# Layer 3 attention: fewer mask products on TensorE, the rest of the causal mask as zeros written by GpSimd

## The edit

The corner of the flips is 128 keys by 128 queries. Before, four products per head and corner (of 32, 64, 96 and 128 columns) put the large negative number on every later key. After, one product of 128 columns puts it on the keys of later groups of four keys; the keys of the query's own group that lie behind it keep their exponentials, and GpSimd then writes zeros over every later key in the exponentials. The mix waits for GpSimd. It moves from odd ticks (j = 3, 5, ..., and 1 of the next batch) to even ticks (j = 4, 6, ..., and 0 and 2 of the next batch), and the copy of its result on ScalarE moves by one tick.

```diff
-                    pe.wait_ge(veiled, 8)
-                for part in range(4):
-                    w = 32 * (part + 1)
-                    for c, a, e in regions(quad):
-                        for r in (2 * half, 2 * half + 1):
-                            ins = nc.tensor.matmul(flip_ps[u % 2][:, r % 2, a:a + w], one[rows(r), part, :], veil[rows(r), part, 0:w],
-                                                   start=False, stop=True, skip_group_check=True)
+                    pe.wait_ge(veiled, 12)
+                for c, a, e in regions(quad):
+                    for r in (2 * half, 2 * half + 1):
+                        ins = nc.tensor.matmul(flip_ps[u % 2][:, r % 2, a:a + P], four[rows(r), :], veil[rows(r), :],
+                                               start=False, stop=True, skip_group_check=True)
                 ins.then_inc(flipped, 1)
...
-                pe.wait_ge(expd, n * TICKS + 2 * quad + 2)
+                pe.wait_ge(masked, n * TICKS + 2 * quad + 2)
...
-                    if j % 2 == 1 and j >= 3 and 0 <= n < NB:
-                        mix(n, (j - 3) // 2)
-                    if j == 1 and 0 <= n - 1 < NB:
-                        mix(n - 1, TICKS // 2 - 1)
+                    if j % 2 == 0 and j >= 4 and 0 <= n < NB:
+                        mix(n, (j - 4) // 2)
+                    if j in (0, 2) and 0 <= n - 1 < NB:
+                        mix(n - 1, TICKS // 2 - 2 + j // 2)
...
-                    if j == 2 and 0 <= n - 1 < NB:
+                    if j == 3 and 0 <= n - 1 < NB:
                         copy_mixed(n - 1, 3)
-                    if j in (8, 14, 20) and 0 <= n < NB:
-                        copy_mixed(n, (j - 8) // 6)
+                    if j in (9, 15, 21) and 0 <= n < NB:
+                        copy_mixed(n, (j - 9) // 6)
...
+            def mask(n, j):
+                u = n * TICKS + j
+                pool.wait_ge(expd, u + 1)
+                for c, a, e in regions(j % 6 // 2):
+                    corner = p[:, u % P_RING, :, a:a + P]
+                    ins = nc.gpsimd.affine_select(out=corner, in_=corner, compare_op=ALU.is_ge, fill=0.0, base=0,
+                                                  pattern=[[0, 2], [1, P]], channel_multiplier=-1)
+                ins.then_inc(masked, 1)
...
             for n in ROUNDS:
                 for j in range(TICKS):
+                    if 0 <= n < NB:
+                        mask(n, j)
```

More of the change, by code:

```diff
@@ L2185, in alibi_attention_block @@
         hide = st.sb("hide", [P, P], BF16)
-        one, veil = st.sb("one", [P, 4, P], BF16), st.sb("veil", [P, 4, P], BF16)
+        four, veil = st.sb("four", [P, P], BF16), st.sb("veil", [P, P], BF16)
         top, split = st.sb("top", [P, TPS, HEADS]), st.sb("split", [P, TPS, 2, HEADS])
@@ L2193, in alibi_attention_block @@
         ones_cleared, ones_laid, hide_laid, later_laid = (st.sem(n) for n in ("ones_cleared", "ones_laid", "hide_laid", "later_laid"))
-        cleared, veiled = st.sem("cleared"), st.sem("veiled")
+        cleared, veiled, masked = st.sem("cleared"), st.sem("veiled"), st.sem("masked")
         odd_made, odd_taken = st.sem("odd_made"), st.sem("odd_taken")
@@ L2510, in _ @@
             nc.gpsimd.memset(v_aug[:].rearrange("p e t h c -> p (e t h) c")[:, :, W:W + 1], 1.0).then_inc(ones_laid, 1)
-            nc.gpsimd.memset(one[:], 0.0).then_inc(cleared, 1)
+            nc.gpsimd.memset(four[:], 1.0).then_inc(cleared, 1)
             nc.gpsimd.memset(veil[:], 0.0).then_inc(cleared, 1)
@@ L2514, in _ @@
             for r in range(4):
-                nc.gpsimd.affine_select(out=one[rows(r)], in_=one[rows(r)], compare_op=ALU.not_equal, fill=1.0, base=0,
-                                        pattern=[[-32, 4], [1, P]], channel_multiplier=-1).then_inc(veiled, 1)
+                nc.gpsimd.affine_select(out=four[rows(r)], in_=four[rows(r)], compare_op=ALU.is_ge, fill=0.0, base=0,
+                                        pattern=[[1, P]], channel_multiplier=-4).then_inc(veiled, 1)
                 nc.gpsimd.affine_select(out=veil[rows(r)], in_=veil[rows(r)], compare_op=ALU.is_ge, fill=LOWEST, base=0,
-                                        pattern=[[-32, 4], [1, P]], channel_multiplier=-1).then_inc(veiled, 1)
+                                        pattern=[[1, P]], channel_multiplier=-4).then_inc(veiled, 1)
             pool.wait_ge(veiled, 8)
+            for r in range(4):
+                nc.gpsimd.affine_select(out=four[rows(r)], in_=four[rows(r)], compare_op=ALU.is_ge, fill=0.0, base=3,
+                                        pattern=[[-1, P]], channel_multiplier=4).then_inc(veiled, 1)
+            pool.wait_ge(veiled, 12)
             for n in ROUNDS:
                 for j in range(TICKS):
+                    if 0 <= n < NB:
+                        mask(n, j)
                     if j == 2 and 1 <= n + 2 < NB:
```

## The program it belongs to

```python
rel = jnp.abs(pos[:, None] - pos[None, :])
bias = -slopes[:, None, None] * rel[None, :, :]
causal = pos[:, None] >= pos[None, :]
bias = jnp.where(causal[None, :, :], bias, -jnp.inf)
...
scores = jnp.einsum('bhqd,bhkd->bhqk', q, k) * scale
scores = scores + _alibi_bias_causal(l, scores.dtype)[None]
attn = jax.nn.softmax(scores, axis=-1)
out = jnp.einsum('bhqk,bhkd->bhqd', attn, v)
```

## The kernel as it stood

| what | value |
|---|---|
| time, median of 3 runs | 2194.92 us (2179.55 to 2199.51) |
| span of the profiled execution | 2183.0 us |
| TensorE matmul busy, whole span | 1841.4 us (84%) |
| VectorE busy, whole span | 1349.2 us (62%) |
| ScalarE busy, whole span | 1205.7 us (55%) |
| GpSimd busy, whole span | 467.5 us (21%) |
| first and last mask product (L2244) | 1784.5 and 2101.0 us |
| mask products | 2048, median 198 ns of one |
| exponentials (L2357) | 192, 1785.3 to 2101.3 us |

### One profiled run, no edit

How to read it: one execution, slowest core, us unless ns; L and a number is a source line. 1 busy time by engine, 2 the same in 40 slices (tenths; PEclk the granted TensorE clock), 3 DMA queues, 4 the chain that set the end, 5 groups by cost and what they waited for, 6 DMA issues and landing times. The chain is left out here.

```text
span 2183.0 us, 46051 instructions
## 1 busy us (share of the span) xinstructions
PE 1841.4 (84%) x16582; PEld 1222.0 (56%) x16582; DVE 1349.2 (62%) x3964; ACT 1205.7 (55%) x2499; POOL 467.5 (21%) x552
## 2 busy tenths in 40 slices
PE   3497994558678999999999999997892489999988
PEld 3364994437555565655556555564782244445557
DVE  4776221643256777777777777774665566777625
ACT  1354553334437777777777777774233115666653
POOL 0262453363411212121200000000363200000000
PEclk9999997668879999999999999999996558999989
DMA  3411774147561000000000000021684223224001
GB/s 137 119 42 42 258 263 140 39 145 240 170 205 47 14 11 11 12 13 13 11 4 2 2 2 2 2 59 40 213 272 139 68 85 122 75 79 132 8 1 39
DMA packets 119968, 178.92 MB, mean 82 GB/s; under 512 B 16312, under 2 KB 76832, under 8 KB 119296
## 3 DMA queue, kind: packets, MB, share of 16 engines
q1 hardware_dynamic: 108400, 148.66, 21.2%
q0 software_dynamic: 10912, 22.53, 3.1%
q10 hardware_dynamic: 432, 4.79, 0.5%
HBM read 68.97 MB, written 45.72 MB: 53 GB/s over the span
## 5 line engine op out<-in xcount | busy, mean ns | idle before, releaser
L1939 ACT ACTIVATE t_p<-t_p,t_low 128x512 f32<-128x512 f32 x512 | 371.0, 725 | 198.0 <-DVE t_low L2005 197.7
L2005 DVE CUSTOM_DVE_ANT_0 t_p<-bank,L_skewed 128x512 f32<-128x512 f32 x512 | 333.3, 689 | 201.3 <-PE bank L1824 200.7
L2357 ACT ACTIVATE alibi_p<-pair 128x1024 f32<-128x1024 f32 (+1 forms) x192 | 168.2, 884 | 128.0 <-PE pair L2244 127.5
L1841 PEld LDWEIGHTS pair<-ident,t_p 64*128 64x128 f32 x4096 | 167.6, 139 | 79.1 <-issue 60.6
L2416 DVE CUSTOM_DVE_ANT_0 alibi_junk<-bank,alibi_later 128x512 bf16<-128x512 f32 (+1 forms) x256 | 150.6, 623 | 67.9 <-PE bank L2256 65.1
L2099 POOL COPY t_wide<-t_inverse 128x512 f32<-128x512 f32 x64 | 39.4, 616 | 706.6 <-DVE t_inverse L2021 706.6
L1841 PE MATMUL pair<-ident,t_p 64*128 64x64 f32 x4096 | 177.5, 223 | 1.7 <-ACT t_p L1939 0.3
L1824 PE MATMUL bank<-t_k_hi,t_q_hi 64*128 64x512 f32 x512 | 139.8, 538 | 3.5 <-DVE t_low L2005 3.5
L1791 PE MATMUL pair<-t_hT,L_wo 64*128 64x512 f32 x256 | 134.1, 604 | 0.9 <-DVE t_hT L2028 0.8
L2256 PE MATMUL bank<-alibi_k_aug,alibi_q_aug 32*128 32x512 f32 (+1 forms) x256 | 103.7, 529 | 32.9 <-DMA alibi_k_aug<-aug_k 14.9
L1787 PE MATMUL bank<-L_wv,xnT 64*128 64x512 f32 x240 | 125.5, 603 | 0.0
(11 more groups left out here) (564 smaller groups left out, 4576.8 us busy)
## 6 DMA issues: line engine op xcount, KB each, us to landing
L0moe_w<-L_packed SPq DMA_DIRECT2D x43, 578.0 KB
L2moe_w<-L_skewed SPq DMA_DIRECT2D x43, 450.0 KB, 3.2
L1moe_w<-L_packed SPq DMA_DIRECT2D x27, 578.0 KB, 3.4
alibi_q_aug<-aug_q SPq DMA_DIRECT2D x8, 1024.0 KB, 7.3
alibi_k_aug<-aug_k SPq DMA_DIRECT2D x8, 1024.0 KB, 7.2
L_skewed<-bias_table SPq DMA_DIRECT2D x16, 448.0 KB, 10.2
slots<-g ACTq DMA_DIRECT2D x3, 1560.0 KB, 9.8
L1norm_rows<-answers SPq DMA_DIRECT2D x8, 512.0 KB, 4.2
```

The lines of the kernel that those rows point to most:

```text
L1841: ins = nc.tensor.transpose(turn_ps[r][:, at:at + HALF], p[rows[r], u % RING, j * P:(j + 1) * P], k.ident[rows[r], rows[r]])
L1939: nc.scalar.activation(p[:, u % RING, :], p[:, u % RING, :], ACT.Exp, bias=low[:, u % 16:u % 16 + 1], scale=-1.0, accum_out=sums[:, n % 2, ...
L2005: nc.vector.tensor_tensor_reduce(out=p[:, u % RING, :], in0=score_ps[h][:], in1=skewed[:, (n % PAIRS) * 2 + h, start:start + SEQ], scale=- ...
L2357: nc.scalar.activation(p[:, u % P_RING, :, 0:w], flip_ps[u % 2][:, :, 0:w], ACT.Exp).then_inc(expd, 1)
```

## On the chip

Run time went up by 1.4%.

The changed kernel takes 2220.22 us (median of 4 runs, 2208.93 to 2229.13). Against the kernel before on the same chip (2189.28 us, now the median of 4 runs) the ratio is 1.0142, with a 95% interval of 1.0094 to 1.0189: it is slower by 31 us. The profiled execution has a span of 2227.4 us, against 2183.0 us before.

A forecast was written before the change was run, and what follows sets the result against it. The prediction took a loop between TensorE and VectorE to bound the stage. About +17 us over seven batches with scores, less about 3 us in the last, led to 2209 us, with 2172 to 2240 holding it 8 times in 10.

The forecast's parts named there:

- The stage is a loop between TensorE and VectorE: In the stage of the change: two ticks take 3.33 us from score to score, set by TensorE and VectorE alternating.
- The rival: In the stage: TensorE's work is the limit; 0.15 to 0.3 us per tick over 192 ticks return, giving 2160 us.
- Mix and transpose behind one another: In even ticks holding an odd job: the mix joins the transpose, making two ticks 3.8 us, 0.45 longer.
- the 0.45 that was carried on: Lengthening in us of a pair of ticks with mix and transpose together, summed for five of twelve pairs per batch.
- About +2.4 us per batch, +17 us in all by the order: Twelve pairs per batch: five at +0.45, three at +0.2, four at -0.12 us; +17 us over seven batches with scores.
- the piece from the release of the second bank to the mix: In a pair of ticks: one score and eight veils, estimated to shrink from 0.42 to 0.3 us.
- the last batch 3 us: In the last batch, which has no scores: shorter veils gain about 3 us.
- GpSimd's zeros cost nothing: In the corners: one or two of GpSimd's selects fit into a tick of 1.67 us, so no wait was expected.
- The sum, 2209 us: Whole kernel: predicted time, with 2172 to 2240 us holding it 8 times in 10.
- the case it gave 0.43: Whole kernel: slower by over 1%, chance 0.43, beside 0.32 for within 1% and 0.25 for faster by over 1%.

## Looking back

### Why the forecast of a slower kernel came true, and what it missed

The slowdown of 31 us has two causes, of about equal size in the first measurement: the order of TensorE's work, which the prediction had (15 us when it was changed alone), and TensorE's clock, which it did not have (an estimated 16 us, what is left).

*The order.* The mix moved into the even ticks, where most of the odd jobs stand, and a batch (one sequence, from one projection of its values to that of the next) rose at full clock from 40.73 to 43.55 us. With the mix moved alone, four mask products and no zeros by GpSimd, a batch took 43.68 us and the kernel 1.0069 of the time before. With the mix put back, one product and GpSimd's zeros, a batch took 40.07 us.

*The clock.* With three of four mask products gone the granted clock of TensorE fell to its lower level again and again. Over the whole kernel its median in the timed runs was 0.907, and 0.895 when the changed kernel was measured a second time, against 0.917 before. With the product issued four times in the odd ticks, where TensorE waits for VectorE, and the mix and GpSimd's zeros as in the changed kernel, it was 0.918 and the kernel took 1.0069. With the fewer products and the zeros in the order of before it was 0.907, and the kernel took 1.0064 in spite of its shorter batch. All of the change together took 1.0142, and 1.0209 in the second measurement.

Step by step:

- *The stage is a loop between TensorE and VectorE, not bounded by TensorE's work.* Right at full clock. After the change TensorE has fewer products and the stage is longer. The rival, that the order costs nothing and some 35 us come back, falls with the kernel that changed the order alone (15 us slower); and the fewer products in the order of before bring 0.66 us per batch, some 5 us over seven.
- *Mix and transpose behind one another make a pair of ticks 3.8 us instead of 3.33.* Right: 3.86 us in the trace, in the pieces that were named. (Those pieces add up to 0.48 more than 3.33, not the 0.45 that was carried on; this changes the total by about 1 us.)
- *About +2.4 us per batch, +17 us in all by the order.* Right in size: 2.82 us per batch at full clock (43.55 less 40.73), an estimated 20 us over seven, and 15 us for the kernel with the order alone.
- *Six mask products (veils) fewer in a tick bring the piece from the release of the second bank to the mix from 0.42 us down to 0.3, and the last batch 3 us.* Mis-sized. The piece became 0.37 us. The gain of the fewer products is 0.66 us per batch where the order is that of before (40.07 against 40.73), and 0.13 us in the new order (43.55 against 43.68 with four). The last batch, taken between two additions of the output bias on VectorE, took 28.4 us with the order of before and one product (2072.17 to 2100.59 us), against 29.3 before (2068.63 to 2097.91 us): 0.9 us, not 3.
- *GpSimd's zeros cost nothing.* Right as to waiting: 0.407 us for a corner, 1.3 us of waiting for them on TensorE over the stage (0.2 ahead of matmuls, 1.1 ahead of weight loads), and the maxima of VectorE as long as before.
- *The sum, 2209 us.* This is 14 us above the 2194.92 before; measured were 31 us above 2189.28. The measured 2220 lies in the range, but a term was missing that is as large as the whole forecast change (31 us less the 15 of the order leaves 16): every duration of the sum was taken at full clock, and nothing was put down for a fall of the clock. The granted clock of the stage went from 0.95 to 0.85. The 14 us of the sum are 0.6%, and the order alone took 0.69%, both within 1%. So the forecast had the direction and the order's part by its mechanism, but that the kernel came out slower by over 1%, the case it gave 0.43, is owed to the clock that it left out: in that it was lucky. Where the clock is down, the stage is also no longer the loop of the first step: with the mix back in the odd ticks and four products in the even ones, one profile had 48 us at a clock of 0.51, and in them TensorE was busy 47.37 us and VectorE 22.84.

What the clock costs can be read from two batches of the changed kernel, one with the clock full and the next with a fall in it (batch length, then busy times and the granted clock):

```profile
1900.35:1943.90 43.55, 38.23 (x372) 19.15 (x368) 30.77 (x114) 25.30 (x33) 15.05 (x34) 1.00 0.24 76
1943.90:1992.49 48.59, 43.79 (x373) 20.81 (x369) 30.85 (x114) 25.30 (x33) 15.04 (x34) 0.86 0.29 91
```

The work of VectorE, ScalarE and GpSimd is the same in both. A clock of 0.86 means 28% of the 48.59 us at the lower level (1.2 instead of 2.4 GHz), 13.6 us, and the batch is 5.0 us longer. In the stage of the profiled execution the lower level lasted some 108 us (30% of 361) against 32 us before (10% of 318). The extra 76 us cost by this rate an estimated 28 us; the order cost an estimated 20 us (seven batches at 2.82). The sum of 48 is near the 42.7 us by which that stage is longer (358.7 us against 316.0). Why it is 5 us too large is not shown; the two costs may overlap where a batch runs at the lower level. This was the slowest of the four runs of the changed kernel, so it lost more to the clock than the median run.

The Trainium skill, page "TensorE: Matmul & The Clock Gate", section "A second HAM failure mode: psum-queue depth-cycling", tells of a kernel that cycled through PSUM banks, in which TensorE idled shortly between groups of matmuls and its clock went up and down between two levels. The changed kernel agrees with it, with 5.32 us of idle in a batch of 43.55, and falls in three of its five whole batches between 1853 and 2083 us. The kernel with the order alone does not bear out idle time as the whole of the reason: 4.18 us of idle in a batch of 43.68, and the full clock from about 1830 to 2096 us, with five whole batches in it.

What stays open: which property of the work lets the clock fall. Idle time alone is not it, since the kernel with the order of before and one product idled only 2.86 us of 40.07 and lost the clock for short times. That the fewer products let the clock fall is shown in the new order, where issuing the product four times in the odd ticks brought it back. In the order of before it is not shown as clearly: with the mix in the odd ticks and the product issued four times in the even ones the kernel took 1.0043, against 1.0064 with one product, and the intervals overlap. GpSimd's zeros may have a part in it there; no kernel had the fewer products without them. Nor is it known why the clock comes up at different times near the start of the stage: two profiles of that last kernel differ there by 48 us at the lower level.

### What to carry to other kernels

Where two engines pass a few buffers back and forth, look at what the one does while the other works: a job there is free, and the same job moved behind another one is paid for, whatever the busy shares say (here a transpose of 0.59 us made a pair of ticks 0.53 us longer). Before matmuls are taken away from an engine that is not the limit, look whether they stand in idle time, since then they cost little (here 0.13 us of a batch of 43.68); in this kernel the clock fell when they were gone, and putting them back into idle time won time. A sum of durations at full clock should say what it assumes about the clock.

### What the runs showed of the hardware that was not expected

Adding matmuls made a kernel faster: with the mask product of the changed kernel issued four times in the odd ticks the granted clock of the stage was 0.96 in place of 0.85, and the ratio 1.0069 in place of 1.0142. The removal of three products of four changed a batch at full clock by only 0.13 us in the new order. And the kernel with the mix in the odd ticks, GpSimd's zeros and four products in the even ticks, identical in its instructions, took 2176.18 us in one profile and 2200.85 us in another (on another chip; on the first one its ten runs spread from 2176.18 to 2202.48 us), and most of the difference is the clock in the first 90 us of one stage.
